# A decoder's loop over batch groups, written out as one sequence

**Trace summary.** How to read it: one execution, slowest core, us unless ns; L and a number is a source line. 1 busy time by engine, 2 the same in 40 slices (tenths; PEclk the granted TensorE clock), 3 DMA queues, 4 the chain that set the end, 5 groups by cost and what they waited for, 6 DMA issues and landing times. The chain is left out here.

```text
span 5652.1 us, 82883 instructions
## 1 busy us (share of the span) xinstructions
PE 5157.4 (91%) x29024; PEld 2646.7 (47%) x29024; DVE 2826.8 (50%) x6586; ACT 2968.7 (53%) x10228; POOL 411.3 (7%) x930
## 2 busy tenths in 40 slices
PE   7999999989899999998989999999898999989989
PEld 4444444554444444555444444455544444445553
DVE  5255555562525555556252555555625255555562
ACT  5444565564544446556454444655645444465564
POOL 0000101110000010211000001021100000102110
PEclk9999999999999999999999999999999999999999
DMA  1100000000010000000001000000000100000000
GB/s 37 41 6 6 18 18 12 5 1 15 25 41 6 6 18 18 12 5 1 17 23 41 6 6 19 20 9 5 1 17 23 41 6 6 23 16 9 5 1 19
DMA packets 22513, 86.01 MB, mean 15 GB/s; under 512 B 2512, under 2 KB 3024, under 8 KB 21968
## 3 DMA queue, kind: packets, MB, share of 16 engines
q1 hardware_dynamic: 22096, 80.58, 4.4%
HBM read 78.47 MB, written 2.10 MB: 14 GB/s over the span
## 5 line engine op out<-in xcount | busy, mean ns | idle before, releaser
L1115 ACT ACTIVATE work<-bank,rowmax 128x128 f32<-128x128 f32 (+1 forms) x3072 | 1063.5, 399 | 190.1 <-DVE rowmax L1428 190.1
L573 PE MATMUL bank<-mask_causal,identb 128*128 128x512 bf16 x2940 | 816.7, 389 | 43.0 <-issue 28.6
L1428 DVE TENSOR_REDUCE rowmax<-bank 128x4 f32<-128x512 f32 (+2 forms) x1152 | 608.7, 578 | 431.0 <-PE bank L725 314.8
L742 PE MATMUL bank<-ident,work 128*128 128x128 f32 (+1 forms) x4096 | 628.1, 279 | 149.8 <-DVE probsT L1489 114.6
L1115 ACT ACTIVATION_READ_ACCUMULATOR work<-bank,rowmax 128x1 f32 x3072 | 755.3, 246 | 0.0
L742 PEld LDWEIGHTS bank<-ident,work 128*128 128x128 f32 (+1 forms) x4096 | 473.4, 142 | 365.5 <-DVE probsT L1489 188.3
L1226 ACT ACTIVATE work<-bank,small 128x512 f32<-128x512 f32 x544 | 371.2, 688 | 479.0 <-PE bank L938 478.5
L965 PE MATMUL bank<-work,slot 128*128 128x512 f32 x1344 | 611.8, 592 | 0.0
L1685 DVE SCALAR_TENSOR_TENSOR part<-bank,small,sq 128x512 f32<-128x512 f32 x192 | 144.1, 751 | 794.7 <-PE bank L965 784.8
L1489 DVE COPY probsT<-bank 128x512 f32<-128x512 f32 (+2 forms) x832 | 475.6, 600 | 50.6 <-PE bank L742 44.5
L1762 POOL TENSOR_TENSOR ptmp<-work 128x512 f32<-128x512 f32 (+1 forms) x128 | 127.7, 998 | 5002.6 <-ACT work L1113 4940.6
(11 more groups left out here) (287 smaller groups left out, 6955.9 us busy)
## 6 DMA issues: line engine op xcount, KB each, us to landing
slot<-in_w_stream SPq DMA_DIRECT2D x68, 512.0 KB, 3.3
slot<-in_w_stream SPq DMA_DIRECT2D x32, 768.0 KB, 3.9
slot<-in_w_stream SPq DMA_DIRECT2D x32, 384.0 KB, 3.0
small<-in_w_small SPq DMA_DIRECT2D x1, 2288.0 KB, 8.7
x<-in_x SPq DMA_DIRECT2D x8, 256.0 KB, 3.6
out<-x SPq DMA_DIRECT2D x8, 256.0 KB, 2.0
ctx<-in_ctx SPq DMA_DIRECT2D x8, 77.0 KB, 3.5
```

The lines of the kernel that those rows point to most:

```text
L573: nc.tensor.matmul(b[:], identb[:], mask["causal"][:].unsqueeze(1).to_broadcast([P, 4, P]), start=True, stop=True)
L742: ins = nc.tensor.transpose(b[0:nk, j * P:(j + 1) * P], probs[t % 2][:, r, j, 0:nk], ident[:])
L1115: ins = nc.scalar.activation(out, raw, ACT.Exp, bias=top, accum_out=expsum[t % 2][:, 4 * r + j:4 * r + j + 1])
L1428: V.tensor_reduce(m[:, 4 * r:4 * r + J], banks.where(("scores", n, c, s, r))[:, 0:J * nk] .rearrange("p (j k) -> p j k", j=J), AX_X, ALU.m ...
```

**Starting point.**

| | value |
|---|---|
| median of three runs | 5651.73 us |
| the profiled execution's own time | 5653.67 us |
| its span in the profile | 5652.1 us |
| TensorE busy | 5157.4 us, 91% of the span |
| ScalarE busy | 2968.7 us, 53% |
| VectorE busy | 2826.8 us, 50% |
| HBM read and written | 78.47 MB and 2.10 MB |
| mean granted clock of TensorE | 0.983 of full speed |

**Reference program.**

```python
x = ln(x + attention(x, rope, causal))            # L0
x = ln(x + cross_attention(x, ctx))
x = ln(x + moe(x, 8 experts, top 2, one shared))
x = ln(stack_of_4(x, local and linear attention, mlp))   # L1
x = ln(x + cross_attention(x, ctx))
x = ln(x + moe(x, 8 experts, gated))
x = ln(x + attention(x, causal))                  # L2
x = ln(x + two_blocks(x, ctx))
x = ln(x + x @ ternary_weight)
x = ln(x + attention(x, relative positions))      # L3
x = ln(x + cross_attention(x, ctx))
x = ln(x + block(x))     # attention, then moe on ln1 with a second norm: ln2, residual, and the outer ln
```

**Patch.** The loop is gone: the four groups are one list of stages, whose names carry the group (`L0_attn#2`), so that `segments` and `crossing` go over the boundary between two groups as over any other. x is loaded into a buffer of its own (`xin`), and L0's attention reads it and adds it as its residual. The sync engine issues the next group's x and context behind the piece of expert 4 of the last mixture of experts, goes on with the next group's weight pieces, and stores the group's result ahead of the next group's piece of expert 4. The first norm of the next group, which writes x, waits for that store. The barrier and the clearing of semaphores come once, at the end. `warm(40)` stays ahead of the sequence. Program text is indented less and is otherwise the same; the core of the diff, without the indentation:

```diff
-    e = mha("L0_attn", "x", ("x_loaded", ""), "x", "u", mask="causal", rope=True)
+    e = mha("L0_attn", "xin", ("x_loaded", ""), "xin", "u", mask="causal", rope=True)
...
-SEQ, LAST = sequence()
+def all_groups():
+    out = []
+    for g in range(GROUPS):
+        seq, end = sequence()
+        for st in seq:
+            st["group"] = g
...
+        out += seq
+    return out
+
+SEQ = all_groups()
...
-    stream = pieces()
...
+    stream, big_at, slot_cols = [], {}, 0
+    for g in range(GROUPS):
+        column = 0
+        for p in pieces():
...
+            p["group"], p["slot"], p["column"], p["width"] = g, len(stream) % SLOTS, column, n
+            column += n
+            stream.append(p)
...
-        with nc.Fori(0, BATCH // GROUP) as g:
             with nc.Block() as block:
...
                         dve.wait_ge(*have("rstd", (n, c)))
+                    if st["dst"] == "x" and st["group"] and untagged(n)[0] == "L0_attn_ln":
+                        dve.wait_ge(*have(f"stored{c}", (st["group"] - 1, c)))
...
                 @block.sync
                 def _(sp):
+                def load(g):
                     for c in C:
-                        sp.dma_start(B["x"][c][:], io["x"][:, bass.ds(g * (GROUP * P) + c * TOK, TOK)]
...
+                        if g:
+                            sp.wait_ge(*have("residual", (tagged("L0_attn", g - 1), c)))
+                        sp.dma_start(B["xin"][c][:], io["x"][:, g * GROUP * P + c * TOK:g * GROUP * P + (c + 1) * TOK]
+                                     ).then_inc(*made(f"x_loaded{c}", (tagged("", g), c), 16))
+                        if g:
+                            sp.wait_ge(*have("v_raw", (tagged("L3_xattn", g - 1), c)))
...
+                def store(g):
+                    for c in C:
+                        sp.wait_ge(*have("normed", (tagged("L3_ffn_ln", g), c)))
...
+                load(0)
                     for i, p in enumerate(stream):
+                    if p["group"] and p["name"] == tagged("L0_ffn", p["group"]) + f"_{SLOTS}":
+                        store(p["group"] - 1)
...
+                    if p["group"] < GROUPS - 1 and p["name"] == tagged("L3_ffn_moe", p["group"]) + f"_{SLOTS}":
+                        load(p["group"] + 1)
+                store(GROUPS - 1)
                     for c in C:
-                        sp.wait_ge(*have(end[0], (end[1], c)))
-                        sp.dma_start(io["out"][:, bass.ds(g * (GROUP * P) + c * TOK, TOK)], B["x"][c][:]
-                                     ).then_inc(*made("stored", c, 16))
-                    sp.wait_ge(*have("stored", CHAINS - 1))
+                    sp.wait_ge(*have(f"stored{c}", (GROUPS - 1, c)))
```

More of the change, by code:

```diff
@@ L723, in scores @@
                                     for r in pair:
                                         g32 = slice(32 * r, 32 * r + 32)
-                                        nc.tensor.matmul(banks.where(("scores", n, c, s, r))[:, 0:J * nk],
-                                                         B["q"][c][g32, s * P:(s + 1) * P], km[c][g32, s, 0:J, 0:nk],
-                                                         start=not st["mask"], stop=True
-                                                         ).then_inc(*made("scores", (n, c, s, r)))
@@ L829, in xattn_head @@
-                    def xattn_head(st, c):
-                        n = st["name"]
-                        if c == 0:
+                                        b = banks.where(("scores", n, c, s, r))
+                                        ins = nc.tensor.matmul(b[:, j * nk:(j + 1) * nk], q4[c][g32, j, s * P:(s + 1) * P],
+                                                               k4[c][g32, j, s * nk:(s + 1) * nk], start=True, stop=True)
+                                        if j == 3:
+                                            ins.then_inc(*made("scores", (n, c, s, r)))
+                            else:
+                                for r in pair:
+                                    g32 = slice(32 * r, 32 * r + 32)
+                                    nc.tensor.matmul(banks.where(("scores", n, c, s, r))[:, 0:J * nk],
+                                                     B["q"][c][g32, s * P:(s + 1) * P], km[c][g32, s, 0:J, 0:nk],
+                                                     start=not st["mask"], stop=True
+                                                     ).then_inc(*made("scores", (n, c, s, r)))
@@ new lines, in mha, with turn @@
+                    between = 0 if D == 16 else 2 if D == 32 or st["rel"] or nk < P else 0 if st["mask"] else 1
+                    def turn(t):
+                        c, s = items[t]
+                        for r in blocks(st):
+                            if r == 0 and (st["linear"] or st["rel"]):
+                                warm(1 if st["linear"] and t >= 2 else 4, "wide")
+                            if r and between:
+                                warm(between, "wide")
+                            b = bank(("turned", n, c, s, r), (turned_by(st, r), (n, c, s, r)), "turned")
+                            pe.wait_ge(*have("probs", (n, c, s, r)))
+                            for j in range(J):
+                                ins = nc.tensor.transpose(b[0:nk, j * P:(j + 1) * P], probs[t % 2][:, r, j, 0:nk],
+                                                          ident[:])
+                            ins.then_inc(*made("turned", (n, c, s, r)))
@@ new lines, in output @@
+                    def output(c):
+                        if D == 32 and c == 0:
+                            arrived(n + "_out")
+                        b = bank(("proj", n, c), ("residual", (n, c)), "attend" if c else "turned")
+                        pe.wait_ge(*have("context", (n, c, PER - 1)))
+                        if D == 32:
+                            for j in range(4):
+                                ins = nc.tensor.matmul(b[:, 0:TOK], W(n + "_li1")[:, j * P:(j + 1) * P], q4[c][:, j, :],
+                                                       start=(j == 0), stop=(j == 3))
+                        else:
+                            o = B["oL1" if st["linear"] else "o"][c]
+                            ins = nc.tensor.matmul(b[:, 0:TOK], weight(st, "o"), o[:], start=True, stop=True)
+                        ins.then_inc(*made("proj", (n, c)))
@@ new lines, in mha @@
+                    for t in range(GROUP + 2):
+                        if t >= 2:
+                            turn_spread(t - 2)
+                        if t == GROUP + 1:
+                            step(then)
+                        if t < GROUP:
+                            scores(t)
+                        for _ in range(st["hooks"].count(t)):
+                            step(second)
+                        if t == (0 if st["linear"] else 3):
+                            drain(second)
+                        if st["linear"] and t in (2, 5):
+                            global_heads(t // 3)
+                        if t >= 2:
+                            attend(t - 2)
+                        if 1 <= t <= GROUP:
+                            turn(t - 1)
+                        if t == GROUP + 1:
+                            step(then)
+                        for c in C:
+                            if t == output_step(c):
+                                output(c)
@@ new lines, in xattn_head @@
+                def xattn_head(st, c):
+                    n = st["name"]
+                    if c == 0:
+                        warm(4)
+                    pe.wait_ge(*input_of(st["after"], c))
+                    pe.wait_ge(*input_of(("ctx_loaded", tagged("", st["group"])), c))
+                    b = bank(("q_raw", n, c), ("q", (n, c)))
+                    nc.tensor.matmul(b[:, 0:TOK], W(n + "_Wq"), B["x"][c][:], start=True,
+                                     stop=True).then_inc(*made("q_raw", (n, c)))
+                    b = bank(("k_raw", n, c), ("k", (n, c)))
+                    nc.tensor.matmul(b[:, 0:CTOK], W(n + "_Wk", CTX_DIM), B["ctx"][c][:], start=True,
+                                     stop=True).then_inc(*made("k_raw", (n, c)))
+                    rows_of(st, n, c, B["ctx"][c], W(n + "_Wv", CTX_DIM), CTX_DIM, CTX_LEN, P)
+                    yield
@@ new lines, in xattn, with scores @@
+                def xattn(st, second, then):
+                    n = st["name"]
+                    def scores(c):
+                        b = bank(("xscores", n, c), ("xexp", (n, c)))
+                        pe.wait_ge(*have("q", (n, c)))
+                        pe.wait_ge(*have("k", (n, c)))
+                        for s in S:
+                            ins = nc.tensor.matmul(b[:, s * CTX_LEN:(s + 1) * CTX_LEN], cols(B["q"][c], s),
+                                                   B["k"][c][:, s * CTX_LEN:(s + 1) * CTX_LEN], start=True, stop=True)
+                        ins.then_inc(*made("xscores", (n, c)))
+                    scores(0)
```

(171 more changed lines are left out.)

1996 lines of the change are left out of this document (904 added, 1092 removed).

**Estimate beforehand.** TensorE sets the pace inside a group, unchanged; only the hand-over is on the path at three boundaries. Each falls from 33.2 to 11.1 us, so 5651.7 - 66 = 5586 us, with 8 chances in 10 for 5570 to 5600.

**Effect.** Change in run time: -1.2%.

| | before | changed |
|---|---|---|
| median, beside each other on one chip | 5652.33 us (4 runs, 5650.98 to 5657.88) | 5589.3 us (4 runs, 5575.81 to 5597.74) |
| ratio | | 0.988, 95% interval 0.9868 to 0.9892 |
| profiled execution's own time, and its span | 5653.67 us, 5652.1 us | 5597.74 us, 5596.0 us |
| mean granted clock of TensorE | 0.983 | 0.983 |

The changed kernel is 63 us faster by the medians (61 to 75 us by the interval). Its runs lie 22 us apart where the four of before lie within 7, and the profiled one is its slowest; from the slowest to the fastest their mean granted clocks are 0.983, 0.984, 0.986 and 0.988.

A forecast was written before the change was run, and what follows sets the result against it.

The forecast's parts named there:

- the three places where one group hands over to the next: Group boundaries: centring matmul to first scores takes 11.1 us instead of 33.2, 22 us saved each, 66 for three.
- the centring: Last chain's closing norm at a boundary: its centring matmul, counted at 1.1 us.
- four fills: Between the centring matmul and the next group's projections: four fill matmuls, counted at 0.9 us.
- projections to scores: Next group's first attention: taken as now, 1446.37 - 1438.80 = 7.6 us.
- the rest of the closing norm put in between: Closing norm's variance matmul and multiplication, placed between centring and first scores: 1.5 us.
- the steps: Old boundary: store lands, engines meet, x asked for again at 1423.15 us, 44 fill matmuls of 12.42 us, then projection.
- the rest of the program: Outside the hand-overs: start of first group and last store stay, other instructions execute the same, so no time changes.
- The way to the other side: Later groups: rotating PSUM banks cause waits of over 22 us each, ending at about 5665 us; chance of slower 0.03.

**Why the prediction was right.**

The prediction was that the change saves its time at the three places where one group hands over to the next and nowhere else, about 22 us each, for a total of 5586 us. The measured median is 5589.3 us, 63 us under that of before, and the main cause is that one: from the last chain's centring matmul to the next group's first scores the profile shows 9.9 us instead of 33.2, so 23.3 us per hand-over and 70 us for three.

**The sum for a hand-over.** The prediction said 1.1 us for the centring, 0.9 for four fills, 7.6 from projections to scores and 1.5 for the rest of the closing norm put in between, 11.1 in all; measured were 0.9, 0.9 and 8.2 with the norm's part in it, 9.9 in all. The norm's part was mis-sized, 0.6 instead of 1.5 us: its variance matmul (at 1423.34 us in the profile) runs while VectorE is still rotating the queries and keys, until 1425.49, and hardly holds them up.

**What the hand-over was made of.** The prediction named the steps and did not price them apart. Taking them away in steps gave, in us from the centring matmul to the first scores (means of three boundaries):

| version | centring to scores | the step |
|---|---|---|
| loop, barrier, 40 fills, late load of x | 33.2 | |
| written out four times, all else kept | 27.5 | loop 5.7 |
| and the 40 fills run ahead of the first group only | 21.9 | fills 5.6 |
| one sequence without barrier, x into its own buffer, asked for behind each chain's store | 13.8 | barrier, awaited store and closing norm 8.1 |
| x asked for during the last experts | 9.9 | load 3.9 |

So no single step is the gain. The third takes away several things at once: the barrier, the wait for the store, and the last chain's closing norm, which took 6 us from its centring to the end of its last multiplication and now runs beside the next group's work; they were not separated. Written out with all else kept the kernel took 0.998 of the time before, not clear of noise, though each hand-over was 5.7 us shorter; also without the fills 0.9925; as one sequence with the late load 0.9888; as changed 0.988, 0.9858 and 0.9862 on three occasions. Putting 40 fills (matmuls on constants, which only keep TensorE busy) back at each boundary of the changed kernel made each hand-over 8.6 us longer, and the kernel took 0.9944 of the time before. The loop's 5.7 us is, at the first boundary, TensorE starting 4.1 us later after the centring, and its fills taking 12.4 us instead of 11.1 at a lower granted clock (0.77 over them against 0.86); whether the jump or the fetching of the program behind it holds TensorE was not separated.

**What the prediction left out.** It took the rest of the program for unchanged. The stages are, but their time isn't. In the changed kernel's first profile, of the slowest of its four runs, the four group bodies (each from a group's first projection to the centring matmul of its last chain) together took 5549.9 us, 17 more than before, so the span fell by 56 us and not by the 72 between the centring matmuls and the next projections. They are longer where TensorE's granted clock is at half: body by body, from 1376.7 us with 23.9 us at half clock to 1398.7 us with 64.9. Most of this is no property of the new program: in two further profiles of the same kernel the bodies summed to 5525.4 and 5536.2 us, against 5532.7 before. Only the first group's excess came back each time, 1386.1 to 1387.1 us where the one profile of before has 1380.4, again with more time at half clock (41.0 to 44.4 us against 27.3). The clock is also what the runs' spread goes with: the four times, 22 us apart, stand in the order of their granted clocks, 0.983 to 0.988. Fills on constants in four gaps of each group took the kernel before to 0.9958 and the changed one to 0.9835 of the time before, and with them in both the change is worth 70.6 us, 66 in the hand-overs and 4 in the bodies of the two profiles.

That the forecast came within 3 us is in part luck. The hand-overs gave more than it said and the bodies took some back in this comparison; on two other chips the same two kernels lay 83 and 78 us apart (5657.0 and 5574.2 us, 5663.4 and 5585.1), more than three hand-overs, and the kernel before was not profiled there. By those ratios the forecast would have been 12 to 15 us too high, still inside its range of 5570 to 5600.

**The way to the other side.** The prediction feared that the PSUM banks, which rotate on over the groups, would make later groups wait. The second group seemed to bear it out once, with 1398.7 us, but took 1381.0 and 1383.4 us in the two further profiles with the same banks.

What stays open is why one and the same gap lets the clock fall in one execution and not in another. The two kernels with the loop written out and the barrier kept, with and without the 40 fills at the later boundaries, run the same instructions in their first group; its body had 44.4 us at half clock in the one and 30.7 in the other. In the kernel before the last three turns each spent 34.1 us of their body at half clock, and the first 27.3, while in the changed kernel the groups differ; that a loop with a barrier repeats itself in this and a sequence doesn't was seen in these profiles and not put to a test, and the loop written out with its barrier (44.4, 34.1, 44.4 and 44.4 us) doesn't speak for it.

**What to carry to other kernels.**

A boundary between turns is to be measured from the last work that the old turn needs to the first step that the new one can't do without, not from the store to the load: here a hand-over of 25.6 us, from the centring matmul to the next projection, shrank to 1.7 with the same work done but for 40 fills. Fills that keep the clock up belong only where the engine waits anyway; ahead of a turn whose input is there already they were 8.6 us of plain delay, and in the gaps of the bodies four places (0.9835 of the time before) gave as much as fifteen (0.9829). When a change removes waits, compare the time at half clock stage by stage before calling a difference in unchanged stages a cost of the program.

**What the runs showed of the hardware that was not expected.**

TensorE's clock fell to half not only in the long empty stretches at the boundaries. At the second chain's cross attention in the first group a gap of 2.16 us was followed by a granted clock of 0.63 over 14 us in the changed kernel, and a gap of 2.17 us at the same work by 1.00 in the kernel before. Two written-out kernels that run the same instructions up to there differed likewise, 0.63 and 1.00. The Trainium skill, "TensorE: Matmul & The Clock Gate", section "A second HAM failure mode: psum-queue depth-cycling", tells of a clock that goes up and down from short idles between groups of matmuls; these traces agree, and add that the same instructions can meet the low clock in one execution and not in another.

The return of the hardware loop cost TensorE more than the 1 to 3 us that I had allowed for: in the loop it began 3.4 to 3.7 us after the sync engine had issued its first load of the new turn, written out it began 0.05 us after it, and the way from centring to scores was 5.7 us shorter.
